# Routing statistics taken in the attention before it, its row buffer cleared there too, and the head of the second attention reordered

### Which function is being tuned?

```python
h = tok(x)                                   # DCT, first 64 bins, times W
h = h + attention0(layernorm(h))             # 16 heads, causal softmax
# L0_ffn: 8 experts, each token goes to one
xf = layernorm(h).reshape(-1, 256)           # 4000 tokens
idx = argmax(softmax(xf @ Wg + bg))
y[t] = gelu(xf[t] @ W1[idx[t]] + b1[idx[t]]) @ W2[idx[t]] + b2[idx[t]]
h = h + y
h = h + attention1(layernorm(h))             # linear scores with a decay
h = h + moe1(h)                              # 32 experts, 4 per token, and a shared one
```

### Which lines change?

Six things are done. Statistics of batches 0 to 14 are taken in the first attention, one batch behind; in its last step VectorE adds epsilon, and ScalarE makes the inverse roots as exp(-0.5 ln v). GpSimd's powers in the routing go. The whole of `xs` (8 x 4128 rows of 257 floats, 34 MB) is cleared by 33 DMAs during the first attention, in two parts, and the paddings behind the table go. The table is worked out with tiles on partitions, turned by two TensorE transposes set between the two halves of a weight product ("folding"), and capped in one operation. SyncE reads the first rows of the first three tiles before it waits for the scatters. In the second attention TensorE clears the 44 semaphores, and SyncE loads the weights of the last stage only at its fourth step, so that the third row fetch comes right behind the shared weights.

```diff
+def root(act, g, first, end, group):
+    at = slice(first, end)
+    act.wait_ge(g.eps_done, group)
+    act.activation(g.rstd[:, at], g.rstd[:, at], ACT.Ln).then_inc(g.log_done, 1)
+    act.wait_ge(g.log_done, group)
+    act.activation(g.rstd[:, at], g.rstd[:, at], ACT.Exp, scale=-0.5).then_inc(g.root_done, 1)
...
@@ first attention, SyncE
+            def clear_xs(n):
+                first = n * (2 * DC * CHUNK)
+                end = min(first + 2 * DC * CHUNK, XS_WIDTH)
+                sp.dma_start(xs[:, :].rearrange("(p a) d -> p (a d)", p=128)[:, first:end],
+                             zeros[:, 0:end - first]).then_inc(g.cleared, 16)
...
+            for n in range(XS_CLEARS // 2):
+                clear_xs(n)
             body(Step(B // 2 - 2, 0))
+            for n in range(XS_CLEARS // 2, XS_CLEARS):
+                clear_xs(n)
...
@@ first attention, ScalarE
+                    if isinstance(s.b, int) and s.b == B and t == 2:
+                        root(act, g, 0, NT - 2, 1)
...
-            act.preload_act_table_set("exp_and_others")
+            act.preload_act_table_set("natural_log_exp_and_others")
...
@@ first attention, VectorE
+            def route_statistics(s):
+                settle(added, s.b + 1, 2)
+                for it in range(2):
+                    dve.bn_stats(route_stats[:, s.par, it, :], h[:, bass.ds(s.b * (2 * D) + D * it, D)]).then_inc(g.stat_done, 1)
+
+            def route_moments(s):
+                settle(g.stat_done, 2 * s.b + 2, 3)
+                for it in range(2):
+                    dve.bn_aggr(route_mv[:, it, :], route_stats[:, s.par, it, :]).then_inc(g.mv_done, 1)
+                dve.wait_ge(g.mv_done, 2 * s.b + 2)
+                dve.tensor_copy(g.mv[:, bass.ds(2 * s.b, 2), :], route_mv[:, :, :]).then_inc(g.mv_kept, 1)
...
                         invert_sums(s, t)
+                        if t == 5 and within(before.b):
+                            route_statistics(before)
+                        if t == 7 and within(before.b):
+                            route_moments(before)
+                    elif t == 0:
+                        dve.wait_ge(g.mv_kept, B - 1)
+                        dve.tensor_scalar(g.rstd[:, 0:NT - 2], g.mv[:, 0:NT - 2, 1], EPS, None, ALU.add).then_inc(g.eps_done, 1)
...
@@ routing, TensorE
+            fold_qk(0)
+            for n in range(2):
+                pe.wait_ge(te_set, n + 1)
+                pe.transpose(lps[0:1, 64 * n:64 * n + TILES0], te[:, 2 * n:2 * n + 1],
+                             ident[0:TILES0, 0:TILES0]).then_inc(te_turned, 1)
+            fold_qk(1).then_inc(g.turned, 1)
...
@@ routing, VectorE
-            dve.memset(zero[:, :], 0.0).then_inc(zeroed, 1)
...
-            for b in range(POWERS[1][1]):
-                statistics(b)
+            row_number(0)
+            then(row_number(1))
             norm(0)
             norm(1)
-            for b in range(POWERS[1][1], AHEAD):
-                statistics(b)
+            statistics(B - 1)
...
+            for slot in range(2, SLOTS - 1):
+                row_number(slot)
+            then(row_number(SLOTS - 1))
             for b in range(B):
                 choose(b)
                 if b + 2 < B:
                     norm(b + 2)
-                if b + AHEAD < B:
-                    statistics(b + AHEAD)
                 place(b, b % SLOTS)
...
-            then(dve.tensor_tensor(over[:, :, :], tcst[0:1, C_SEQ:C_SEQ + TILES0].unsqueeze(2).broadcast_to([1, TILES0, E0]),
-                                   tend[0:1, :].unsqueeze(1).broadcast_to([1, TILES0, E0]), ALU.is_ge))
-            then(dve.tensor_reduce(te[:, 0, :], over[:, :, :], AX.X, ALU.add))
...
+            dve.tensor_scalar(over[:, :], tend[0:TILES0, :], tile_no, None, ALU.is_le)
...
+            dve.tensor_reduce(te[:, 0:1], over[:, :], AX.X, ALU.add).then_inc(te_set, 1)
...
+            dve.wait_ge(te_turned, 2)
+            dve.tensor_tensor(tab[:, :].rearrange("a (n t) -> a n t", n=2),
+                              lps[0:1, 0:128].rearrange("a (n t) -> a n t", n=2)[:, :, 0:TILES0],
+                              caps[:, :].rearrange("a (n t) -> a n t", n=2), ALU.min).then_inc(tabled, 1)
...
@@ experts, SyncE (ScalarE had the other half of the paddings)
-            sp.wait_ge(zeroed, 2)
-            sp.wait_ge(pad_set, 1)
-            for e in range(E0 // 2):
-                at = sp.value_load(padi[0:1, e:e + 1], min_val=0, max_val=E0 * XROWS - 128)
-                sp.dma_start(xs[bass.ds(at, 128), :], zero[:, 0:XW]).then_inc(padded, 16)
+            sp.wait_ge(tabled, 1)
...
+            firsts = [first_row(s) for s in range(RING)]
             for s in range(SLOTS):
                 sp.wait_ge(scattered[s], 32 * (B // SLOTS))
-            sp.wait_ge(padded, 16 * E0)
-            sp.wait_ge(tabled, 2)
...
@@ second attention, SyncE
-            for s in g.ffn1_sems.values():
-                sp.sem_clear(s)
-            for e in range(RING1):
-                load_weights1(sp, g, w, e, e, g.ffn1_sems[f"w_in{e}"])
 
             def step(s):
                 k = s.k
+                if k == 0:
+                    sp.wait_ge(sems_cleared, 1)
+                    for e in range(RING1):
+                        load_weights1(sp, g, w, e, e, g.ffn1_sems[f"w_in{e}"])
...
@@ second attention, TensorE
+            for s in g.ffn1_sems.values():
+                pe.sem_clear(s)
+            pe.sem_inc(sems_cleared, 1)
```

More of the change, by code:

```diff
@@ L178, in stage_attention0 @@
         zB = sb("zB", [128, 2, N], F32R)
-        scrap = sb("scrap", [1, 2])
+        scrap = sb("scrap", [1, 4])
+        route_mv = sb("route_mv2", [HT, 2, 2])
+        route_stats = sb("route_stats", [HT, 2, 2, 6])
         rot = sb("rot", [128, 2, 2 * N])
@@ L275, in clear_xe @@
                              zeros[:, 0:ZROWS * ROW]).then_inc(g.cleared, 16)
+            XS_WIDTH = E0 * XROWS // 128 * XW
+            XS_CLEARS = -(-XS_WIDTH // (2 * DC * CHUNK))
+            def clear_xs(n):
[3 more added lines that the diff above has]
+                             zeros[:, 0:end - first]).then_inc(g.cleared, 16)
             def clear_acc(n):
@@ L301, in _ @@
                 sp.dma_start(out[OUTROWS - 128 * (t + 1):OUTROWS - 128 * t, :], zeros[:, 0:D]).then_inc(g.cleared, 16)
-            sp.wait_ge(g.cleared, 16 * (FILLS + ACCROWS // 512 + CAP1 // 128))
+            sp.wait_ge(g.cleared, 16 * (FILLS + ACCROWS // 512 + CAP1 // 128 + XS_CLEARS))
         @block.tensor
@@ L825, in stage_ffn0 @@
         xn = sb("b_xn", [HT, SLOTS, 2, XW])
[L826 to L830, removed]
+        stats = sb("b_stats", [HT, 2, 6])
+        mv, rstd = g.mv, g.rstd
         xT = sb("b_xT", [128, DC, N])
@@ L844, in stage_ffn0 @@
         tend = sb("b_tend", [128, E0])
-        shift = sb("b_shift", [128, E0])
+        shift = sb("b_shift", [128, E0 + 1])
         padf = sb("b_padf", [128, E0])
[L847 to L851, removed]
+        over = sb("b_over", [TILES0, E0])
+        chosen = sb("b_chosen", [TILES0, E0 + 1])
+        te = sb("b_te", [TILES0, 3])
+        caps = sb("b_caps", [1, 2 * TILES0])
         tab = sb("b_tab", [1, 2 * TILES0], I32)
@@ L860, in stage_ffn0 @@
         gate_in, w_in = g.gate_in, sem("b_w_in")
-        ln_stat, ln_mv, ln_eps, ln_pow, ln_done = (sem("b_" + n) for n in ("ln_stat", "ln_mv", "ln_eps", "ln_pow", "ln_done"))
+        ln_done = sem("b_ln_done")
         t_full, t_out = sem("b_t_full"), sem("b_t_out")
@@ L867, in stage_ffn0 @@
         scattered = [sem(f"b_scattered{i}") for i in range(SLOTS)]
-        zeroed, padded, chain, tabled, pad_set = (sem("b_" + n) for n in ("zeroed", "padded", "chain", "tabled", "pad_set"))
+        zeroed, chain, tabled, te_set, te_turned = (sem("b_" + n) for n in ("zeroed", "chain", "tabled", "te_set", "te_turned"))
         tps, lps, rps = ps("b_tps"), ps("b_lps"), ps("b_rps")
@@ L948, in _, with fold_qk @@
             mm.then_inc(g.turned, 1)
-            for half in range(DC):
+            def fold_qk(half):
                 for c in range(DC):
@@ L970, in _ @@
             turn_out(1)
+            root(act, g, NT - 2, NT, 2)
             with act.Fori(2, B) as b:
@@ L991, in statistics @@
                 for it in range(2):
-                    dve.bn_stats(stats[:, 2 * b + it, :], h[:, bass.ds(b * (2 * D) + D * it, D)]).then_inc(ln_stat, 1)
-                dve.wait_ge(ln_stat, 2 * b + 2)
+                    dve.bn_stats(stats[:, it, :], h[:, D * (2 * b + it):D * (2 * b + it) + D]).then_inc(g.stat_done, 1)
+                dve.wait_ge(g.stat_done, 2 * b + 2)
                 for it in range(2):
[L995 to L1000, removed]
+                    dve.bn_aggr(mv[:, 2 * b + it, :], stats[:, it, :]).then_inc(g.mv_done, 1)
+                dve.wait_ge(g.mv_done, 2 * b + 2)
+                dve.tensor_scalar(rstd[:, 2 * b:2 * b + 2], mv[:, 2 * b:2 * b + 2, 1], EPS, None,
+                                  ALU.add).then_inc(g.eps_done, 1)
             def norm(b):
```

(58 more changed lines are left out.)

26 lines of the change are left out of this document (10 added, 16 removed).

### Where does the old version spend its time?

How to read it: one execution, slowest core, us unless ns; L and a number is a source line. 1 busy time by engine, 2 the same in 40 slices (tenths; PEclk the granted TensorE clock), 3 DMA queues, 4 the chain that set the end, 5 groups by cost and what they waited for, 6 DMA issues and landing times. The chain is left out here.

```text
span 1255.1 us, 25256 instructions
## 1 busy us (share of the span) xinstructions
PE 1027.9 (82%) x6866; PEld 813.5 (65%) x6867; DVE 793.7 (63%) x3430; ACT 637.9 (51%) x1857; POOL 894.2 (71%) x926
## 2 busy tenths in 40 slices
PE   6679999999999999999867599948888885488840
PEld 3457777777777777777656477737776674466630
DVE  4676777777777777777478544437888876143423
ACT  2277777777777777777711133325565553122210
POOL 0788889999988989989437535514787878477870
PEclk9799999999999999999965699969999997699985
DMA  5100111101111112000072333232343211399979
GB/s 177 39 16 18 52 52 52 50 10 40 50 51 50 51 50 90 19 1 2 1 217 71 95 98 107 87 112 60 110 127 96 55 25 21 81 239 236 228 124 396
DMA packets 90589, 108.50 MB, mean 86 GB/s; under 512 B 25680, under 2 KB 76424, under 8 KB 90396
## 3 DMA queue, kind: packets, MB, share of 16 engines
q1 hardware_dynamic: 58380, 81.70, 20.2%
q0 software_dynamic: 31568, 25.51, 10.3%
q10 hardware_dynamic: 576, 0.53, 0.1%
HBM read 59.21 MB, written 57.58 MB: 93 GB/s over the span
## 5 line engine op out<-in xcount | busy, mean ns | idle before, releaser
L532 ACT ACTIVATE pr<-sm,nmax 125x125 f32<-125x125 f32 (+1 forms) x512 | 224.6, 443 | 7.5 <-DVE nmax L678 7.4
L778 POOL TENSOR_TENSOR pr<-pr,rinv 125x250 f32<-125x250 f32 (+1 forms) x256 | 203.1, 815 | 16.8 <-DVE rinv L685 16.8
L766 POOL TENSOR_TENSOR rot<-rot,cst 128x500 f32<-128x500 f32 x128 | 149.3, 1166 | 52.6 <-DVE rot L696 50.7
L1841 POOL DMA_INDIRECT xe<-c_xr,c_rowi x128 | 156.0, 1219 | 40.6 <-issue 37.3
L678 DVE CUSTOM_DVE_ANT_0 sm<-Sp,cst 125x125 f32<-125x125 f32 (+1 forms) x512 | 150.1, 350 | 45.7 <-issue 45.7
L539 ACT COPY prT<-PT 125x750 f32<-125x750 f32 x128 | 100.8, 787 | 127.0 <-PE PT L393 127.0
L393 PEld LDWEIGHTS PT<-cst,pr 125*125 125x125 f32 x768 | 93.9, 189 | 48.9 <-issue 47.8
L393 PE MATMUL PT<-cst,pr 125*125 125x125 f32 x768 | 117.3, 289 | 6.4 <-POOL pr L778 6.2
L384 PE MATMUL Sp<-kT,qT 64*125 64x125 f32 (+1 forms) x1024 | 117.7, 349 | 0.6 <-POOL qT L771 0.3
L422 PE MATMUL Pj<-wo,oT 128*125 128x256 f32 x768 | 101.5, 281 | 1.4 <-DVE oT L663 1.4
L422 PEld LDWEIGHTS Pj<-wo,oT 128*125 128x125 f32 x768 | 97.8, 186 | 5.6 <-DVE oT L663 1.6
(11 more groups left out here) (279 smaller groups left out, 2433.2 us busy)
## 6 DMA issues: line engine op xcount, KB each, us to landing
xe<-wraw SPq DMA_DIRECT2D x16, 530.0 KB, 4.9
ffn_x<-xe SPq DMA_DIRECT2D x32, 265.0 KB, 4.1
ffn_wgu<-in_L_ffn_w_gate_up_dram SPq DMA_DIRECT2D x32, 256.0 KB, 3.7
xin<-in_x_dram SPq DMA_DIRECT2D x16, 500.0 KB, 4.0
b_xg<-xs SPq DMA_DIRECT2D x39, 128.5 KB, 2.1
acc<-wraw SPq DMA_DIRECT2D x9, 512.0 KB, 5.8
b_w<-in_L_ffn_W_dram SPq DMA_DIRECT2D x16, 256.0 KB, 6.2
ffn_wdn<-in_L_ffn_w_down_dram SPq DMA_DIRECT2D x32, 128.0 KB, 4.3
```

Source lines behind the costliest of these rows:

```text
L532: e = act.activation(pr[:, t % 2, hd, c], sm[:, t % 2, hd, c], ACT.Exp, bias=nmax[:, t % 2, it, hd:hd + 1], scale=-1.0, accum_out=sums[:, ...
L766: pool.tensor_tensor(turned, turned, cst[:, C_SIN:C_SIN + N].unsqueeze(1).broadcast_to([128, 2, N]), ALU.mult).then_inc(rot_set, 1)
L778: e = pool.tensor_tensor(part, part, rinv[:, t % 2, :, it:it + 1].broadcast_to([HT, 2, HT * (it + 1)]), ALU.mult)
L1841: pool.indirect_dma_start(xe[:, :], bass.IndirectOffsetOnAxis(ap=rowi[:, q, it, c:c + 1], axis=0), xr[:, q, it, :], None, bounds_check=E * ...
```

### How fast was the old version?

| what | value |
|---|---|
| median of 3 runs | 1255.39 us (1252.38 to 1256.25) |
| the profiled execution, its own time | 1256.97 us |
| its span in the profile | 1255.1 us |
| busy: TensorE, VectorE, ScalarE, GpSimd | 1027.9, 793.7, 637.9, 894.2 us |
| first attention, routing, experts, second attention begin | about 0, 634, 722, 822 us |
| spacing of batches in the first attention (input fetches at 457.62 and 493.13) | 35.5 us |
| scatter of normalized rows into `xs`, 32 of them, median from issue to landing | 3.9 us |

### What did the forecast say?

It took TensorE's chain to keep most of the routing loop's pace, with TensorE 97% busy in the first attention. 5.2 + 1.5 + 5.8 + 2.8 - 1.5 = 13.8 us gained gave 1241.6 us, between 1234 and 1250.

### What happened to the run time?

Faster: a run takes 1.2% less time than it did.

| us | before | after |
|---|---|---|
| median of the comparison (4 runs each) | 1253.89 (1251.46 to 1256.25) | 1240.57 (1236.87 to 1242.09) |
| the profiled execution's own time | 1256.97 | 1240.99 |
| its span | 1255.1 | 1239.1 |

The ratio is 0.9882, 95% interval 0.9858 to 0.9907: 13.3 us faster by the medians, 16.0 by the two traces.

The account below looks back on a forecast made before the run.

Parts of the forecast that it names:

- Start of the routing: Routing start: statistics and inverse roots move into the first attention, so the first normalization no longer waits; 5.2 us gained.
- Loop: Routing loop: statistics and GpSimd powers go, but TensorE's chain at clock 0.50 keeps most of the pace; 1.5 us gained.
- End of the routing: Last scatter to first sorted-row fetch: buffer cleared earlier, shorter table chain, fetch waits only for these; 5.8 us gained.
- Clears: First attention: 34 MB cleared at 350 GB/s, half in 48 us; input fetch queued behind lands before its use.
- The forecast's way to a slower kernel: First attention: clears at 200 GB/s, last input 15 us late, VectorE additions 5 us more; about 1262 us; slower: chance 0.05.
- VectorE's additions in the first attention: First attention: about 1.4 us more VectorE work per batch, 15 times, mostly fits idle gaps; 1.5 us charged in all.
- Head of the second attention: Second attention: third row fetch goes first, removing VectorE's 6.95 us idle, but TensorE's own products remain; 2.8 us gained.

### Why the time came out near the forecast, and which steps missed

The change made the kernel 13.3 us faster by the medians (1253.89 to 1240.57, ratio 0.9882, 0.9858 to 0.9907). **The main cause** is three waits that left the critical path: the wait for statistics at the start of the routing (6.7 us by the traces), the paddings and table arithmetic between the last scatter and the first fetch of sorted rows (5.9), and the late third row fetch at the head of the second attention, with the TensorE clock that it had cost (5.7). Against them the first attention grew by 5.8 us. The forecast, 1241.6, was 1 us off, but that closeness is partly luck: two of its steps missed, one by 4.3 us too little cost and one by 2.9 us too little gain, and the misses offset each other.

**Start of the routing: held, a little under-sized.** The forecast was 5.2 us from early statistics. The stretch fell by 6.7, of which 5.2 lie before the first normalization (5.62 us after the routing's first VectorE operation before, 0.45 after). The rest is TensorE: it had idled 2.38 us ahead of its first product and not 7.64, its granted clock was 1.00 from 641 to 643.9 us where it was 0.50 before, and the first turn and logits took 0.62 and 1.08 us instead of 1.07 and 1.84.

**Loop: held.** Forecast 1.5, measured 1.2. VectorE had 6.4 of 46.8 busy us less in the stretch from 645 to 700 us and it hardly mattered. TensorE was 45 us busy at a granted clock of 0.50 in both; that it sets the period is argued from this and not tested.

**End of the routing: held.** Forecast 5.8, measured 5.9. After the last row index the table takes 3.35 us; the last scatter, started at 707.83 and landed at 711.70, is what the fetch at 711.95 waits for. The forecast read one thing wrong: it had all paddings start at 713.65, behind the table. Only ScalarE's four did, and the fetch at 720.00 waited for them (the last landed at 719.14); SyncE's four were issued from 708.08 on. With the clears and the shorter table alone the stretch fell by 5.8 us.

**Clears: held, and the bound on them was too careful.** The forecast had 34 MB of them at 350 GB/s; the DMA engines moved 417 GB/s at a share of 1.01 while they ran. By the Trainium skill ("SBUF — State Buffer", section "SBUF: two separate sides") DMA and engines use different ports, so that a transfer doesn't slow an engine. The traces agree: with the clears alone, batches 1 to 15 of the first attention lost 0.1 us. The forecast's way to a slower kernel, clears at 200 GB/s that hold back the last input fetch, had its condition fail: the fetch, queued behind half of the clears, landed at 513.0 us, 50 us after the clears began, and nothing waited for it.

**VectorE's additions in the first attention: the step that failed most.** It said that 1.4 us more work per batch mostly fits idle gaps and charged 1.5 us in all; the stretch grew by 5.8. The reasoning about gaps was right: with six constants per row set ahead of the attention, and the statistics as they are, batches 1 to 15 lost nothing against before (-0.4 us). What it left out is that a VectorE operation can have to wait for a GpSimd operation that runs at the same time. The 5.8 us are two things:

- 3.6 us of jumps in batches 1 to 15. In the changed kernel VectorE's first row maximum at step 3 of the odd batches from 3 to 13 started 0.12 us late (0.35 in batch 3), and with it an addition to 125x2 numbers behind it. The addition runs beside a pair of GpSimd multiplications, the first 0.60 us long and the second 1.02. Without the delay it began 0.44 us into the pair and ended 0.02 to 0.03 us behind the first multiplication, after 0.17 to 0.20 us. With the delay it began 0.56 us (0.80) into the pair, when the second multiplication was just starting or under way, and in four of six cases ended 0.03 us behind that one, after 0.82 to 1.06 us. Each such wait went into the period of TensorE, which was 97% busy.

  The kernel with the constants' tile and its two clears had neither the delay nor the long waits, and took 1236.74 us (1236.23 to 1238.11) against 1240.57. Changing the form of the addition or of a copy, which was the first explanation, took the jumps away too, but only by the same tile: the form isn't the cause, and the new form waits as well (0.58 us in batch 0, as the old one).

  The Trainium skill ("SBUF — State Buffer", section "SBUF: two separate sides") says that VectorE and GpSimd share a port pair as an exclusive lock, which VectorE needs in a 2-port mode, or for two SBUF inputs while GpSimd reads SBUF; whichever starts first holds it for its whole instruction, and the other is blocked. The traces agree: of the 154 such additions in all kernels that met the pair, 152 ended 0.01 to 0.03 us behind one of the two multiplications (for the slow one of batch 3, 186.95 + 0.82 = 187.77 beside 186.71 + 1.03 = 187.74). The other two began within 0.01 us of the second multiplication, lasted 0.17 us, and that multiplication took 1.04 us instead of 1.02.
- 2.2 us up to the start of batch 1. In part it is a larger cleared tile in batch 0: its clear went from 0.94 to 1.76 us, and TensorE's idle time there from 2.98 to 4.03; with the clears and the table alone the attention lost 2.3 us from there to batch 1. But kernels differ at this place for other reasons too: the whole change without the new head was 0.6 us ahead of the kernel before at batch 1, with the same larger tile. Why is open.

**Head of the second attention: right wait, effect under-sized.** The forecast was 2.8 us from the third row fetch going first, a figure for which it named no row. The wait that it meant is in the traces: 2.67 us until the first output product. But the head gained 5.7, since the clock behind the wait was put at nothing. TensorE had idled 3.22 us there, and its granted clock was 0.51 in the 6 us behind; without the gap it was 1.00, and the same 14 products took 3.30 us instead of 6.28. Products that nobody reads, laid into the gap of the kernel before, kept the clock up in the same way (3.20 us for the 14), though the data still came late. Taking the new head out of the changed kernel cost 5.0 us (1245.61 against 1240.57). Put alone into the kernel before, it made the stage 4.4 us shorter: 3.0 on the 14 products and 1.4 on the wait. There the clock came back to 1.00 only 13.2 us after the stage's start, not 10.6.

**What stays open.** Where the 0.12 us delay comes from: the traces show it as time in which VectorE waited for nothing, and the experiments don't tell the place of the code from that of the tiles. And the three parts, each alone in the kernel before, took 1.4, 0.9 and 1.6 us off the median, each uncertain by about 3, which sums to less than 13.3. Part of it is seen: in the first attention the early statistics alone cost 5.2 us and the clears alone 2.6, together 7.8, where the joint change cost 5.8; and the head alone gained 4.4 us, not 5.7. The rest isn't explained; single runs of the kernel before scatter from 1248.6 to 1262.4.

### What carries over to other kernels?

Price a removed wait ahead of TensorE twice: the wait, and the products behind it that ran at half clock; look at the granted clock in the row after the gap. Work that fits VectorE's gaps costs nothing by its amount, but it can come with a shift of a small operation by a tenth of a microsecond, from the end of one GpSimd operation into the start of the next, and then the wait for it is as long as that operation. So look for a rare long duration of a short operation in the trace (minimum, median and maximum of the line), and compare its end with the end of each GpSimd operation: a row of the timeline can merge two. When an experiment takes an effect away, find out what else it moved, and run that alone, before the form or the operation is blamed.

### What did the runs show of the hardware that was not expected?

- A VectorE operation that waits for GpSimd shows it as duration, not as idle time. The same addition to 125x2 numbers lasted 0.17 to 0.20 us when it began up to 0.46 us into GpSimd's pair (in batches 1 to 13 of the kernel before and of the one with the constants), and ended 0.02 to 0.03 us behind the first multiplication. When it began at 0.56 to 0.57 us, within 0.01 us of the second multiplication, it lasted 1.04 to 1.06 in 13 of 15 cases over three kernels with early statistics, and ended 0.03 us behind the second; in the other two it took 0.17, and the second multiplication 0.02 us more. At 0.80 us it lasted 0.81 to 0.82 in three of three.
- A copy of 125x4 numbers lasted 1.02 us in the batches of the loop, and in the form with two tensor operands 1.01: the length isn't the form's but GpSimd's. It starts beside a multiplication of 1.15 us and ends 0.03 us behind it, as here in the changed kernel; in the last batch it met one of 0.60 us and took 0.50.

```profile
205.94 1.02 DVE L741 COPY route_mv<-route_mv 125x4 f32 x1
```

```profile
205.79 1.15 POOL L811 TENSOR_TENSOR rot<-rot,cst 128x500 f32<-128x500 f32 x1
```

- Clearing writes reached 417 GB/s with the DMA engines fully busy (share 1.01).
- How soon the clock returns differs: after about the same gap of 3.2 us, the c_pv products took 3.56 us in the kernel before and 3.38 in the one without the new head. After a gap of 2.46 us they took 2.21, in the kernel with the clears alone.
